# A two-layer gated convolution: the order of the epilogue, and one matmul for two moments

### What does this kernel compute?

```python
x = x + effm(_gn(x), layer 0)
x = x + effm(_gn(x), layer 1)

def _gn(v): # over the 32 channels of a group and all pixels
    m, s = jnp.mean(g), jnp.var(g)
    return (g - m) / jnp.sqrt(s + eps)

def _effm(x, ...): # gx: one group, 32 channels of 32 x 32
    hw = w_hw @ concat(mean of gx over w, mean of gx over h) + b_hw
    gate = gx * sigmoid(x_h) * sigmoid(x_w)
    x1 = (gate - mu) * rsqrt(var + EPS) * gn_w + gn_b       # per channel
    br1 = prelu(conv3x3(gx, w_b1)) + gx
    br2 = prelu(conv3x3(gx, w_b2, dilation=2)) + gx
    x2 = w_cat @ concat(br1, br2) + b_cat
    x11, x21 = softmax(mean(x1)), softmax(mean(x2))         # over channels
    weights = sum_c x11 * x2 + sum_c x21 * x1
    return gx * sigmoid(weights)
```

### Which lines change?

The last convolution's 12 parts now run with only the logits of instance 6 between the branches; the weights of instance 6 come behind them, and so do its tanh and update on the other engines. Its finish moves from ScalarE to GpSimd. The last instance sums gate and branches on VectorE, like the others, into pre[0] in halves, where it had scaled a block of weights by the softmax for a second pair of matmuls; its logits and constants use another bank (sps). In the second layer the mean and the mean square of x come from one matmul of two columns; the square is taken around zero and VectorE subtracts the squared mean.

```diff
@@ -236,10 +235,19 @@
         MEAN, VAR, LOGIT, KAPPA = slice(0, 1), slice(4, 5), slice(8, 9), slice(12, 13)
+        MOMENTS = slice(VAR.start, VAR.start + 2)
         def weights_bank(n):
             return zps[0] if n.n == LAST else wps
+        def sum_of(n):
+            return pre[0] if n.n == LAST else wsum
+        def share_bank(n):
+            return sps if n.n == LAST else hps
         def img(ap):
@@ -248,6 +256,14 @@
                 eng.wait_ge(sem(name), n.done(per))
+        def sum_x(n):
+            return sm("mom", n, 2)[:, 0:1]
+        def sum_sq(n):
+            return sm("mom", n, 2)[:, 1:2]
         def need_sums(eng, n):
@@ -325,7 +341,10 @@
             def store(n):
...
                     for i, (count, at) in enumerate(n.parts):
-                        sp.wait_ge(sem("fin"), count - TILES)
+                        if n.n == LAST - 1:
+                            sp.wait_ge(sem("fin_pool"), 1)
+                        else:
+                            sp.wait_ge(sem("fin"), count - TILES - (n.n == LAST))
                         sp.dma_start(out[n.tile][:, at], yout[n.tile][:, at]).then_inc(sem(f"store{n.tile}_{i}"), 16)
@@ -467,12 +486,19 @@
+            def final(n):
+                pool.wait_ge(sem("mty"), n.tile + 1)
+                need(pool, "xnew", n)
+                y = yout[n.tile]
+                g.tensor_scalar(y[:], y[:], 0.5 / GX, mt[:, n.tile:n.tile + 1], ALU.mult, ALU.add).then_inc(sem("fin_pool"), 1)
             run_steps([(deviation, 0), (normalise, 0), (half_scale, 0), (deviation, 1), (normalise, 1), (low, 1),
...
                        (gate_rstd, 0), (totals, 1)],
-                      [(gate_mean, 0), (gate_rstd, 0)])
+                      [(gate_mean, 0), (gate_rstd, 0), (final, -1)])
...
         def _(act):
@@ -509,9 +535,12 @@
                     return
+                if n.layer == 1:
+                    a.activation(junk[0][:], x_of(n)[:], ACT.Square, accum_out=sum_sq(n)).then_inc(sem("sqx"), 1)
+                    return
                 need(act, "negm", n)
                 a.activation(junk[0][:], x_of(n)[:], ACT.Square, bias=sm("negm", n),
-                             accum_out=sm("ssq", n)).then_inc(sem("sqx"), 1)
+                             accum_out=sum_sq(n)).then_inc(sem("sqx"), 1)
             def high(n):
@@ -584,7 +613,7 @@
             def kappa(n):
                 need(act, "kappa", n)
-                a.activation(sm("kap", n), hps[:, KAPPA], ACT.Identity).then_inc(sem("kap"), 1)
+                a.activation(sm("kap", n), share_bank(n)[:, KAPPA], ACT.Identity).then_inc(sem("kap"), 1)
             def tanh_weights(n, parts=None):
@@ -610,8 +639,8 @@
                       [(slope2, -1), (square_gate, 0), (exponent, -1), (slope1, 0), (constant_terms, -1), (final, -2),
-                       (kappa, -1), (tanh_weights, -1), (half(slope2, 0), 0), (half(slope2, 1), 0), (final, -1),
-                       (exponent, 0), (constant_terms, 0), (kappa, 0), (half(tanh_weights, 0), 0),
+                       (half(slope2, 0), 0), (half(slope2, 1), 0), (exponent, 0), (constant_terms, 0),
+                       (kappa, -1), (tanh_weights, -1), (kappa, 0), (half(tanh_weights, 0), 0),
                        (half(tanh_weights, 1), 0), (half(final, 0), 0), (half(final, 1), 0)])
@@ -756,14 +785,12 @@
                 v.tensor_scalar(sm("twice", n), first, 2.0, None, ALU.mult).then_inc(sem("twice"), 1)
-                v.tensor_scalar(sm("around", n), first, -float(NPIX), sm("sx", n), ALU.mult,
+                v.tensor_scalar(sm("around", n), first, -float(NPIX), sum_x(n), ALU.mult,
                                 ALU.add).then_inc(sem("around"), 1)
             def mean(n):
                 need(dve, "m", n)
-                need(dve, "gs", n - 4)
-                need(dve, "q", n - 4)
                 v.tensor_scalar(sm("negm", n), hps[:, MEAN], -1.0, None, ALU.mult).then_inc(sem("negm"), 1)
             def moments(n):
@@ -778,14 +805,25 @@
                 need(dve, "sqx", n)
-                v.tensor_scalar(sm("ssq", n), sm("moved", n), sm("v2", n), sm("xsq", n), ALU.mult,
+                v.tensor_scalar(sum_sq(n), sm("moved", n), sm("v2", n), sm("xsq", n), ALU.mult,
                                 ALU.add).then_inc(sem("ssq"), 1)
             def variance(n):
                 need(dve, "var", n)
-                eps = EPS / GX ** 2 if n.layer == 0 else 4 * EPS
-                v.tensor_scalar(sm("veps", n, 2), hps[:, VAR].broadcast_to([P, 2]), eps, None,
+                if n.layer == 0:
+                    v.tensor_scalar(sm("veps", n, 2), hps[:, VAR].broadcast_to([P, 2]), EPS / GX ** 2, None,
+                                    ALU.add).then_inc(sem("veps"), 1)
+                    return
+                mean_scaled, square_scaled = (hps[:, MOMENTS.start + i:MOMENTS.start + i + 1] for i in range(2))
+                need(dve, "gs", n - 4)
+                need(dve, "q", n - 4)
+                v.tensor_scalar(sm("negm", n), mean_scaled, -float(GX ** 2), None, ALU.mult).then_inc(sem("negm"), 1)
+                need(dve, "negm", n)
+                v.scalar_tensor_tensor(sm("var", n), sm("negm", n), mean_scaled, square_scaled, ALU.mult,
+                                       ALU.add).then_inc(sem("var_x"), 1)
+                dve.wait_ge(sem("var_x"), n.tile + 1)
+                v.tensor_scalar(sm("veps", n, 2), sm("var", n).broadcast_to([P, 2]), 0.0, 4 * EPS, ALU.max,
                                 ALU.add).then_inc(sem("veps"), 1)
             def low(n):
@@ -831,7 +869,7 @@
             def logits(n):
                 need(dve, "mx2", n)
-                v.tensor_scalar(lrep[n.n % 4][:], hps[:, LOGIT].broadcast_to([P, CG]), 1.0 / NPIX,
+                v.tensor_scalar(lrep[n.n % 4][:], share_bank(n)[:, LOGIT].broadcast_to([P, CG]), 1.0 / NPIX,
                                 vec["b_cat"][n.layer], ALU.mult, ALU.add).then_inc(sem("logits"), 1)
@@ -847,11 +885,6 @@
-            def gate_weights(n):
-                need(dve, "u", n)
-                v.tensor_scalar(u_blk[:], v_blk[:, n.layer], sm("u", n), None, ALU.mult).then_inc(sem("u_blk"), 1)
             def sum_second(n, parts=None):
@@ -860,14 +893,16 @@
-            def sum_gate(n):
+            def sum_gate(n, parts=None):
                 need(dve, "u", n)
-                need(dve, "pre_c", n)
                 need(dve, "gate", n)
-                need(dve, "w", n - 1)
-                v.scalar_tensor_tensor(wsum[:], gate[n.parity][:], sm("u", n), pre[1][:], ALU.mult,
-                                       ALU.add).then_inc(sem("wsum"), 1)
+                if n.n < LAST:
+                    need(dve, "w", n - 1)
+                for count, at in parts or n.parts:
+                    dve.wait_ge(sem("pre_c"), count)
+                    v.scalar_tensor_tensor(sum_of(n)[:, at], gate[n.parity][:, at], sm("u", n), pre[1][:, at], ALU.mult,
+                                           ALU.add).then_inc(sem("wsum"), 1)
             def update(n, parts=None):
@@ -875,7 +910,7 @@
                     v.scalar_tensor_tensor(xmid[n.tile][:], wps[:], sm("q", n), gx[n.n % 4][:], ALU.add, ALU.mult,
-                                           accum_out=sm("sx", n.after)).then_inc(sem("xnew"), 1)
+                                           accum_out=sum_x(n.after)).then_inc(sem("xnew"), 1)
                     return
@@ -888,14 +923,14 @@
                        (setup_bases, 0), (variance, 3), (gate_rows, 1), (prelu2, 0), (setup_low_blocks, 0)],
-                      [(prelu2, -1), (branch_sums, -1), (mean, 2), (sum_second, -1), (logits, -1),
+                      [(prelu2, -1), (branch_sums, -1), (sum_second, -1), (logits, -1),
                        (row_sums, 2), (variance, 2), (softmax, -1), (sum_gate, -1), (prelu1, 0),
...
                       [(prelu2, -1), (branch_sums, -1), (sum_second, -1), (logits, -1),
-                       (softmax, -1), (sum_gate, -1), (prelu1, 0), (update, -1),
+                       (softmax, -1), (sum_gate, -1), (prelu1, 0),
                        (half(prelu2, 0), 0), (branch_sums, 0), (half(prelu2, 1), 0), (half(sum_second, 0), 0),
-                       (logits, 0), (half(sum_second, 1), 0), (softmax, 0), (gate_weights, 0),
-                       (half(update, 0), 0), (half(update, 1), 0)])
+                       (logits, 0), (half(sum_second, 1), 0), (softmax, 0), (half(sum_gate, 0), 0), (half(sum_gate, 1), 0),
+                       (update, -1), (half(update, 0), 0), (half(update, 1), 0)])
...
         def _(pe):
@@ -965,18 +1000,20 @@
             def mean_x2(n):
                 need(pe, "y", n)
-                need(pe, "kap", n - 1)
-                need(pe, "negm", n + 3 if (n + 3).live else Inst(LAST))
-                need(pe, "veps", n + 3 if n.n == 0 else n + 2 if (n + 2).live else Inst(LAST))
+                if n.n == LAST:
+                    need(pe, "thw", n)
+                else:
```

(56 more changed lines are left out.)

### What does the profiler show before the change?

One profiled execution on the slowest core, in us unless ns is written; L12 is line 12 of the kernel. 1 busy time (PEld: TensorE's weight loads), 2 busy tenths in 40 slices (PEclk: granted clock), 3 DMA queues, 4 the chain that ended last, 5 costly groups with the idle time before them and its releaser, 6 DMA issues.

```text
span 144.0 us, 3872 instructions; the slowest of 8 cores (141.7 to 144.0 us)
## 1 busy us (share of the span) xinstructions
PE 125.0 (87%) x1442; PEld 66.0 (46%) x1442; DVE 112.5 (78%) x224; ACT 81.2 (56%) x149; POOL 95.9 (67%) x173
## 2 busy tenths in 40 slices
PE   0139999999996989988999999999999989899850
PEld 0139998565443434434444543453444435344420
DVE  0588999879819999998699699999997956736930
ACT  5315259352446659554954884667746635754562
POOL 7742588996999987995899489959986953200000
PEclk9999999999999999999999999999999999999997
DMA  3995999996959286858963977389557951030303
GB/s 112 235 309 180 207 219 192 212 217 151 214 126 218 65 183 150 206 113 206 217 150 76 218 160 160 68 202 223 122 136 175 220 154 74 0 147 3 146 0 146
DMA packets 12130, 22.71 MB, mean 158 GB/s; under 512 B 2256, under 2 KB 4560, under 8 KB 12112
## 3 DMA queue, kind: packets, MB, share of 16 engines
q1 hardware_dynamic: 12112, 22.47, 64.0%
HBM read 2.96 MB, written 2.10 MB: 35 GB/s over the span
## 4 chain that ended last, share of the span: by engine, by line
PE 52%; DVE 23%; ACT 7%; issue 7%; POOL 5%; DMA 3%; SPq 0%; DVEq 0%; POOLq 0%; ACTq 0%
PE zps L950 31%; PE wps L1038 8%; DVE xs L751 5%; PE wps L1027 5%; DMA xin<-x_in 3%; ACT slope L559 3%; DVE pre L806 3%; PE hps L974 2%; DVE pre L860 2%; DVE xs L743 2%; PE hps L1015 1%; PE hps L989 1%; PE hps L997 1%; POOL v_blk L405 1%; DVE xin L882 1%
## 5 line engine op out<-in xcount | busy, mean ns | idle before, releaser
L950 PE MATMUL zps<-rep,whi 128*32 128x512 f16 (+1 forms) x768 | 65.0, 385 | 1.8 <-issue 1.8
L950 PE MATMUL zps<-rep,wlo 128*32 128x512 f16 (+1 forms) x384 | 37.9, 383 | 0.0
L950 PEld LDWEIGHTS zps<-rep,whi 128*32 128x32 f16 (+1 forms) x768 | 20.6, 95 | 29.3 <-issue 10.6
L559 ACT ACTIVATE slope<-zps,slope_b,par 128x1024 f32<-128x1024 f32 (+1 forms) x17 | 19.5, 1148 | 14.2 <-PE zps L950 14.2
L806 DVE SCALAR_TENSOR_TENSOR pre<-zps,bias,slope 128x1024 f32<-128x1024 f32 (+1 forms) x17 | 20.7, 1216 | 5.4 <-ACT slope L559 5.2
L423 POOL TENSOR_TENSOR gate<-gx,colp 128x1024 f32<-128x1024 f32 x8 | 19.8, 2474 | 6.3 <-DVE pre L860 5.9
L828 DVE SCALAR_TENSOR_TENSOR gate<-thw,gate 128x1024 f32<-128x1024 f32 x8 | 14.9, 1856 | 0.8 <-POOL gate L423 0.8
L378 POOL TENSOR_TENSOR small<-small,nums 128x2 f32<-128x2 f32 x8 | 9.6, 1196 | 8.7 <-DVE small L788 8.7
L398 POOL TENSOR_TENSOR hl<-gx,hl 128x1024 f16<-128x1024 f32 x7 | 14.5, 2067 | 0.8 <-ACT hl L524 0.2
L1038 PE MATMUL wps<-wsum,v_blk 128*128 128x512 f32 x28 | 13.7, 613 | 0.0
L950 PEld LDWEIGHTS zps<-rep,wlo 128*32 128x32 f16 (+1 forms) x384 | 10.3, 96 | 7.2
(11 more groups left out here) (155 smaller groups left out, 216.6 us busy)
## 6 DMA issues: line engine op xcount, KB each, us to landing
rep<-hl SPq DMA_DIRECT2D x64, 136.0 KB, 3.0
rep<-hl SPq DMA_DIRECT2D x32, 131.8 KB, 2.6
rep<-hl SPq DMA_DIRECT2D x32, 127.5 KB, 3.0
xin<-x_in SPq DMA_DIRECT2D x3, 512.0 KB, 8.0
out<-xin SPq DMA_DIRECT2D x3, 512.0 KB, 3.3
xin<-x_in SPq DMA_DIRECT2D x2, 256.0 KB, 4.0
w_cat<-cat_in SPq DMA_DIRECT2D x1, 512.0 KB, 9.0
out<-xin SPq DMA_DIRECT2D x2, 256.0 KB, 2.1
```

What stands on the lines that cost most here:

```text
L559: a.activation(slope[k][:, at], zps[k][:, at], ACT.Identity, bias=col("slope_b", la, k), scale=vec[f"a_b{k + 1}"][la]).then_inc(sem(f"slop ...
L950: ins = t.matmul(zps[k][g * CG:(g + 1) * CG, half * HALF:(half + 1) * HALF], w[0:used, la, k, d, :], rows, start=(d == 0 and p == 0), stop ...
```

### How fast was the old version?

| what | value |
|---|---|
| time, median of 2 runs | 146.33 us (145.94 to 146.72) |
| the profiled execution: its time | 146.09 us |
| the same execution: span of the slowest core | 144.0 us |
| spans of the 8 cores | 141.7 to 144.0 us |
| TensorE matmul (PE) busy | 125.0 us, 87% |
| VectorE (DVE) busy | 112.5 us, 78% |
| ScalarE (ACT) busy | 81.2 us, 56% |
| GpSimd (POOL) busy | 95.9 us, 67% |
| share of the chain that ended last | PE 52%, DVE 23%, ACT 7%, issue 7%, POOL 5% |

### What was expected?

The prediction took TensorE to bound the second half of the loop. From 146.3 us it subtracted 1.0 for the loop and 1.5 for the epilogue, giving 143.8 us, range 142.2 to 146.0.

### Did it help?

Run time went down by 2.0%.

The changed kernel takes 143.36 us (median of 11 runs), the kernel before took 146.2 us over the 10 runs measured with it. The ratio is 0.980 with a 95% interval of 0.977 to 0.984: faster by 2.9 us, about 2% (1.6 to 2.3%). Medians are over all runs and ratios over the fast ones alone, in which no die of the chip is slowed, so the two need not agree exactly. The profiled execution took 142.87 us, with spans of 138.4 to 141.1 us on the eight cores.

The account below looks back on a forecast made before the run.

Parts of the forecast that it names:

- The main cause: Epilogue: the last six convolution parts no longer wait for instance 6's weights and end about 4.2 us sooner, not gained in full.
- The loop: Second half of the loop: removing the mean's matmul pair from four TensorE-bound rounds saves 1.5 us, 1.0 us kept.
- the prediction's strongest counter-argument: Loop: VectorE's sums fall behind TensorE, 0.5 us a round, epilogue gains nothing; about 148 us; slower by over 2%: 0.04.
- ScalarE's queue in the epilogue: Before the last slopes: later softmax and ScalarE's remaining work let them end near 130.3 instead of 132.9, 2.6 us sooner.
- TensorE in the way: After the last slopes: instance 6's weights, gx part and constants delay the last weights; about 1.1 of 2.6 us goes back.
- the tanh, update and finish behind it keep their form: Behind the last weights: these operations stay as before, with no further change counted; 1.5 us kept at the end.

### Why was the prediction right, and where it wasn't?

The forecast was 143.8 us, between 142.2 and 146.0, from 1.0 us saved in the loop and 1.5 us in the epilogue. Measured were 143.36 us. The main cause is the one it named: the last convolution's second half no longer waits behind the weights of the instance before it. It shortens the stretch from the second branch's slope of instance 6 to the last slopes from 14.3 to 10.5 us, and every kernel with the old order has 14.3 there. With only that order put back in the changed kernel the time was 146.65 us, 0.5% above the kernel before. The order doesn't do it alone, though. With the new order and the last sum left on TensorE the kernel took 144.25 us against 145.75 of the kernel before (ratio 0.991, where 0.995 is the work of the two moments); the sum on VectorE in that order gives the rest, and in the old order it gives nothing, even with TensorE kept busy (0.996). That the finish of instance 6 runs on GpSimd was not tested alone.

The loop. It said that the mean's own pair of matmuls, 0.38 us in four rounds, is worth 1.5 us, of which 1.0 stays because VectorE is nearly full. With the one matmul for two moments alone the kernel took 144.93 us against 145.63, 0.7 us less (0.2 to 1.1). Two terms were mis-sized. The removed pair takes 0.38 us in two of the four rounds and 0.31 in the others, and the pair behind it now takes 0.36 in place of 0.28 us, so 0.30 or 0.23 us is saved, 1.1 us in four rounds. And VectorE's added operations bring its sum to within 0.1 us of the matmuls that read it (it ends at 86.42 us, they start at 86.48 and take 1.98 us of the chain in place of 1.82), in three rounds on seven cores and in two on the eighth. At 0.12 to 0.16 us each that takes back 0.3 to 0.5 us, an estimate. This is the prediction's strongest counter-argument (VectorE holds TensorE by 0.5 us a round, about 148 us), come true at a quarter to a third of its size.

ScalarE's queue in the epilogue. The prediction let the last slopes end 2.6 us sooner, held back by the softmax, a slope, constants and a finish on ScalarE. The engine was the right one and the term was too small: the stretch up to the last slopes shrank by 3.8 us, from 14.3 to 10.5 (medians of the cores). Two things make the difference. The softmax of instance 6 was to start 1.5 us later and started 1.0 us later. And from there to the end of the last slopes the prediction has 5.5 us (123.3 + 1.5 to 130.3), and it took 4.7: it had put the listed durations end to end, but these operations start before the listed end of the one ahead. The finish of instance 5 starts at 125.32 and the next slopes at 126.36, 1.04 us for a listed 1.14, and two half slopes take 1.43 us for two listed 0.78.

TensorE in the way. It said that the weights of instance 6 and the part from gx, now behind the convolution, give back 1.1 us. The stretch from the last slopes to the last finish grew from 8.45 to 9.4 us, 1.0 us, and TensorE's chain has no hole in it. With the last sum put back on TensorE in the new order, which adds two pairs of matmuls there, the stretch was 11.1 us and the kernel 144.25 us: work on TensorE is on the path at this place. With the old order and ten idle matmuls, where the weights of instance 6 are out of the way, it was 8.6 us.

The step that failed outright is "the tanh, update and finish behind it keep their form", as if the path ended there. They do, but the stores behind them don't: the store of instance 6, 512 KB, now leaves just before the last two of 256 KB, the DMA engines are full (share 0.99, 397 GB/s), and it is 3.5 us from the last finish to the end of the span in place of 2.6. Without the store of instance 6 it was 2.5 to 2.7 us again on all cores. The too small term before and this missing one nearly cancelled, by luck: 3.8 - 1.0 - 0.9 = 1.9 us for a forecast of 1.5, and with 0.3 us too much for the loop the total comes out closer than its terms; the new epilogue alone measured 2.0 us less (143.8 against 145.63). The Trainium skill, "DMA: Bandwidth & Descriptors", section "Issuing engines are not separate DMA queues", says that all DMAs of a core run on the same 16 engines and interleave; by that rule another issuing engine for the last stores would not help. No run here tried that.

What the prediction didn't see at all is the clock. The new order has a second merit: it keeps TensorE busy up to the last weights. The old order with the sum moved to VectorE leaves it idle for 2.55 us, the granted clock falls to 0.50, and the last four matmuls take 3.76 us in place of 1.96. With ten idle matmuls in that gap, order still put back, the ratio to the kernel before went from 1.005 to 0.996 (146.65 to 144.92 us). Putting the order back thus costs 3.6 us in all by the ratios, 1.3 us of it the clock and 2.3 us the convolution. The kernel before had filled the gap with its own matmuls at a clock of 1.00. So against it only the 2.3 us are a gain, of the order together with the sum on VectorE; the clock is what that sum would have lost in the old order.

### What carries over to other kernels?

Look for work of the instance before the last that nothing urgent waits for, and try it behind the last instance's long stage: here it filled TensorE while the other engines worked through the tail, and its clock stayed up. It also stood on the path there (1.0 us), and paid fully only together with less work on TensorE at the end. A change that empties an engine near the end should be checked for what its next instructions then cost. When a tail is shortened, follow the path to the landing of the last store: what was written early before may now be written at the same time. And ScalarE's queue was shorter here than the sum of its listed durations; use the distance from start to start.

### What did the runs show of the hardware?

- With the order put back, TensorE ran about 1 us of one-column matmuls and then idled for 2.55 us before the last burst, and on all eight cores the granted clock fell to 0.50, on five ahead of the burst and on three within it. Four matmuls that take 1.96 us at full clock took between 2.81 and 3.76 us, depending on the core. Filled with ten or eighteen idle matmuls, the gap left the clock at 1.00 there.
- A two-column matmul in place of two one-column ones saved 0.23 to 0.30 us of TensorE's chain, not the 0.31 to 0.38 us that the removed pair was listed with.
- On core 1 of the changed kernel, the last of the three small operations on VectorE took 0.17 us in one round, while GpSimd was idle, and 0.46 and 0.45 us in the next two, in which it ended with GpSimd's large gate multiplication (82.34 to 84.71 us there; the small one 84.27 to 84.73). That it waits for GpSimd is read from the timelines alone; no run took it apart.
- A store of 512 KB just ahead of two of 256 KB took the DMA engines to a share of 0.99 and 397 GB/s, and the smaller ones landed after 3.5 us; without it they took 2.2 us.
